# Preln attention and mixture of experts on one core: GpSimd adds the spread maxima to the four copied score blocks instead of VectorE

## The chip, the cores and the metric

The kernel runs on one core of one Trainium2 chip. The core has five engines with a queue of instructions each: TensorE (PE), VectorE (DVE), ScalarE (ACT), GpSimd (POOL) and SyncE (SP). They run beside each other and meet at semaphores. The metric is the device time of one execution in microseconds.

## The reference

Four sequences of 1024 tokens of width 128 pass through two blocks, each normalised first and added back. All is float32.

```
x = x + attention(layernorm(x))      # scores = (h*w_lhs) @ (h*w_rhs)^T, softmax over t, times h
x = x + moe(layernorm(x))            # 8 experts, hidden 512, the best 2 of each token

scores = jnp.einsum('nsd,ntd->nst', lhs, rhs)
attn = jax.nn.softmax(scores, axis=2)
out = jnp.einsum('nst,ntd->nsd', attn, x)
...
logits = xf @ router_w.T
topk_probs, topk_idx = jax.lax.top_k(jax.nn.softmax(logits), 2)
h = gelu(x @ w_fc[e] + b_fc[e]);  y = sum_e gate_e * (h @ w_proj[e] + b_proj[e])
```

## The kernel before

**Attention.** The batches b = 0 to 3 go one after the other; a batch has two units of 512 tokens (unit u = 2b and 2b + 1). Scores come in 16 blocks of 128 rows by 512 columns: 8 in FIRST (rows 0 to 3 of 128, both column halves) and 8 in SECOND (rows 4 to 7). The score matrix is symmetric, so the maxima of its rows are those of its columns too. The four blocks of FIRST with column half 1 (n = 1, 3, 5, 7) can pass the exponent only when the second unit's maxima are known; ScalarE copies them from PSUM into `again` in SBUF (`keep_again`, L891). VectorE takes the maximum of each row (`row_max`, L1347).

**The exponents.** The negated row maxima are turned into a row (`turn_negs`, `keep_rows`), and TensorE adds them to a score block in PSUM with a product of ones (`shift_scores`, L1059). ScalarE then writes `prob` = exp of the block: `exponent(b, n)`, n = 0 to 15 (L895). Exponents 0 to 11 read PSUM. Exponents 12 to 15 read `again` in SBUF; for them the maxima are spread into `bank[1]` (`spread_rows`, L1062), and VectorE adds that bank to each of the four blocks (`shift_again`, L1355). `attend(b, n)` multiplies `prob` with h.

**The end of a batch, engine by engine.** The order of each queue is written out by hand.
- ScalarE, behind `keep_rows(2b+1)`: exponents 8, 9, then `high_parts(2b+2)` (hT_hi and q_hi of the next batch, L884 and L885), exponents 10, 11, 12, then `high_parts(2b+3)`, exponents 13 to 15.
- VectorE: `add_attention(2b)`, `shift_again` of blocks 0 and 1, `split_h2(2b-1)` (L1411), `low_parts(2b+2)`, `shift_again` of blocks 2 and 3, `low_parts(2b+3)`, then `find_slots(b-1)` (L1482), which gives every token of the last batch its slot and sets `meta_made`. In batch 3 there are no low parts.
- TensorE: `attend(b, 8..10)`, `turn_h(2b+3)`, `attend(b, 11)`; at the next batch's head `score`, `attend(b, 12)`, and `route` (L1075), which waits for `low_parts(2b+3)`.
- GpSimd: the scatters of tokens to their experts' slots (`dispatch`, L753), paced by exponents and maxima of later batches, small steps of the norms, and the power of the gates (`gate_powers`, L764). The scatters of batch b - 1 wait for `meta_made`. In batch 0 it also reduces the weights' peaks over the partitions (L830).

**FFN.** Behind the attention, 40 tiles of 256 slots go through the experts; tables of tiles (`make_table`, on VectorE) say what a tile holds, and SyncE loads the tiles of the second group when the second table and the scatters of batch 2 are there.

Of the kernel before, what the change touches and what calls it, by code (L numbers as in the profile page):

```python
# [8 lines left out]
P = 128  # L9
# [13 lines left out]
def preln_attention_moe(nc, x, w_lhs, w_rhs, router_wT, w_fc, b_fc, w_proj, b_proj, out):  # L23
# [13 lines left out]
    BT = NT // B  # L37
# [31 lines left out]
    with ExitStack() as ctx:  # L69
# [25 lines left out]


        again = sb("again", [P, TU, HALF], F32)

        neg_piece = sb("neg_piece", [P, 2, TU, 2], F32)
        neg_max = sb("neg_max", [P, 2, TU], F32)  # L100
# [154 lines left out]
        rows_made = sem("rows_made")  # L255
        again_kept = sem("again_kept")
        rows_spread = sem("rows_spread")
        again_shifted = sem("again_shifted")
        shifted = sem("shifted")
        exp_made = sem("exp_made")  # L260
# [407 lines left out]
        def _(pool):  # L668
# [95 lines left out]
            def gate_powers(b):  # L764
# [3 lines left out]
                    pool.wait_ge(slots_made, 4 * b)  # L768
                pool.tensor_tensor(gate2[:, :], euler[:, :], gap[:, :], ALU.pow).then_inc(gate_exp, 1)

# [26 lines left out]
            for b in range(B):  # L800
                if b == 1:
                    for i in range(3):
                        low_part(i)
                if b >= 2:
                    dispatch_max(b - 2)
                    dispatch_next(b - 2, 0)
                if b >= 1:
                    scale_ln2(2 * b - 1)
                if b == 1:
                    for i in range(3, EMPTY_PIECES):  # L810
                        low_part(i)
                    clear_empty()
                    for half in range(2):
                        store_empty(half)
                if b == 2:
                    for i in range(EMPTY_PIECES, PIECES):
                        low_part(i)
                if b >= 2:
                    dispatch_next(b - 2, 1)
                if b >= 1:  # L820
                    gate_powers(b - 1)
                if b >= 1 and b + 1 < B:
                    dispatch_own(b - 1, 0)
                if b == B - 1:

                    for i in range(2):
                        dispatch(b - 1, i)
                if b == 0:
                    pool.wait_ge(peak_made, 1)
                    pool.partition_all_reduce(peaks[:, :], peak[:, :], P, RMAX).then_inc(peaks_made, 1)  # L830
                if b + 2 < B:
                    scale(2 * b + 4)
                    scale(2 * b + 5)
                scale_ln2(2 * b)
                if b >= 1 and b + 1 < B:
                    dispatch_own(b - 1, 1)
# [32 lines left out]
        def _(act):  # L869
# [17 lines left out]
            def keep_rows(u):  # L887
                act.wait_ge(neg_turned, u + 1)
                act.activation(neg_rows[:, :], bank[0][:, :], ACT.Copy).then_inc(rows_made, 1)

            def keep_again(b, r):  # L891
                act.wait_ge(max_made, maxed_at(b, 2 * r + 1))
# [46 lines left out]
            for b in range(B):  # L939
# [35 lines left out]
                for n in range(BT, EXPS):  # L975
                    if n == BT + 2 and b + 1 < B:
                        high_parts(2 * b + 2)
                    if n == BT + 5 and b + 1 < B:
                        high_parts(2 * b + 3)
                    exponent(b, n)  # L980
            for t in range(TU):
                make_h2(2 * B - 2, t)
            high_h2(2 * B - 2)
# [39 lines left out]
        def _(pe):  # L1023
# [74 lines left out]
            for b in range(B):  # L1098
# [16 lines left out]
                    pe.wait_ge(exp_made, exp_at(b - 1, 9))  # L1115
                score(b, 2)
                if b >= 1:
                    pe.wait_ge(again_shifted, TU * b)
                score(b, 3)
                if b >= 1:  # L1120
                    pe.wait_ge(exp_made, exp_at(b - 1, 10))
# [148 lines left out]
        def _(dve):  # L1270
# [81 lines left out]
                    dve.wait_ge(scored, scored_at(b, n))  # L1352
                dve.tensor_reduce(neg_piece[:, r // TU, r % TU, c:c + 1], block_bank(n), AX_X, ALU.max, negate=True).then_inc(max_made, 1)  # L1353

            def shift_again(b, r):  # L1355
                dve.wait_ge(rows_spread, b + 1)
                dve.wait_ge(again_kept, TU * b + r + 1)
                dve.tensor_tensor(again[:, r, :], again[:, r, :], bank[1][:, :], ALU.add).then_inc(again_shifted, 1)

            def join_max(u):  # L1360
                b, half = divmod(u, 2)
                dve.wait_ge(max_made, maxed_at(b, (7, 15)[half]))
# [156 lines left out]
            for b in range(B):  # L1519
# [69 lines left out]
                    take_spread(2 * b + 2)  # L1589
                    take_spread(2 * b + 3)  # L1590
                add_attention(2 * b)
                for r in (0, 1):
                    shift_again(b, r)
                if b >= 1:
                    split_h2(2 * b - 1)
                if b + 1 < B:
                    low_parts(2 * b + 2)
                for r in (2, 3):
                    shift_again(b, r)
                if b + 1 < B:  # L1600
                    low_parts(2 * b + 3)
                if b == 0:
# [136 lines left out]
```

## Time and profile before

| | us |
|---|---|
| runs | 344.12, 347.89, 348.38 |
| median | 347.89 |
| profiled execution | 344.44 |
| its span | 342.6 |
| TensorE busy | 282.7 |
| VectorE busy | 226.3 |
| ScalarE busy | 196.9 |
| GpSimd busy | 186.1 |

The span goes from the first to the last instruction of the core; the execution's own time lies around it. Busy time says how long an engine worked, not that the end waited for it.

### The profile page before, as it was taken

How to read it: one execution, taken by the hardware profiler on the slowest of the kernel's cores; microseconds unless marked ns; L12 is line 12 of the kernel's file. 1: busy time of each engine (PE TensorE's matmuls, PEld its weight loads, DVE VectorE, ACT ScalarE, POOL GpSimd, SP SyncE). 2: the span in 40 equal slices, each digit the busy share in tenths (PEclk: the TensorE clock that was granted, in tenths of full speed). 3: DMA queues.
4: the chain of work that ended last, by engine and by line, in shares of the span. 5: the costliest groups of instructions: out<-in, count | busy, mean ns of one | idle time of the engine just before them, and what ended most of it. 6: DMA issues, size and time to landing. Idle time of an engine off the chain costs nothing.

```text
span 342.6 us, 7934 instructions
## 1 busy us (share of the span) xinstructions
PE 282.7 (83%) x2200; PEld 251.4 (73%) x2201; DVE 226.3 (66%) x906; ACT 196.9 (57%) x397; POOL 186.1 (54%) x242
## 2 busy tenths in 40 slices
PE   1589999899989999989198799999999999995000
PEld 0377987688859887878068699999999999995000
DVE  3765689797888877879877878444444545444055
ACT  3427276796269745445459467677686767762000
POOL 7300006264478837771778777777775656557300
PEclk9998999999999999999769999999999999999555
DMA  6940000003001001100251252433332231111398
GB/s 207 423 169 2 1 1 2 1 2 126 18 24 56 27 8 41 56 33 9 72 136 48 81 136 72 116 98 103 94 98 68 88 85 55 41 48 47 82 352 331
DMA packets 17157, 29.63 MB, mean 86 GB/s; under 512 B 3809, under 2 KB 13025, under 8 KB 16865
## 3 DMA queue, kind: packets, MB, share of 16 engines
q1 hardware_dynamic: 12224, 18.54, 17.2%
q0 software_dynamic: 4896, 10.66, 9.3%
q8 instruction: 17, 0.28, 0.4%
q14 instruction: 20, 0.16, 0.2%
HBM read 16.44 MB, written 12.75 MB: 85 GB/s over the span
## 4 chain that ended last, share of the span: by engine, by line
PE 60%; DVE 16%; issue 9%; DMA 6%; POOL 5%; SPq 1%; ACT 1%; POOLq 0%; DVEq 0%; ACTq 0%
PE av_ps L1248 17%; PE av_ps L1070 12%; PE sc_ps L1231 4%; PE sc_ps L1232 4%; PE sc_ps L1233 4%; DVE neg_piece L1353 4%; DMA raw_proj<-results 4%; POOL slots L761 3%; PE bank L1219 2%; PE sc_ps L1060 2%; DMA res<-in_x_dram 1%; PE bank L1049 1%; PE sc_ps L1047 1%; PE bank L1048 1%; POOL results L854 1%
## 5 line engine op out<-in xcount | busy, mean ns | idle before, releaser
L854 POOL DMA_INDIRECT results<-prob,result_row x80 | 76.7, 959 | 37.3 <-PE sc_ps L1233 18.4
L761 POOL DMA_INDIRECT slots<-stage,slot x64 | 62.9, 983 | 41.4 <-DVE stage L1504 21.9
L1248 PE MATMUL av_ps<-raw_proj,raw_fc 128*128 x640 | 78.2, 276 | 1.1 <-DVE h_all L1661 1.0
L1002 ACT ACTIVATE raw_fc<-sc_ps,bfc,scale_down 128x256 f32<-128x256 f32 x160 | 77.3, 572 | 2.3 <-PE sc_ps L1233 2.3
L1248 PEld LDWEIGHTS av_ps<-raw_proj,raw_fc 128*128 128x128 f32 x640 | 74.4, 192 | 2.5 <-issue 2.0
L1070 PE MATMUL av_ps<-h_all,prob 128*128 128x137 f32 x512 | 68.5, 282 | 1.3 <-ACT again L893 0.8
L1070 PEld LDWEIGHTS av_ps<-h_all,prob 128*128 128x128 f32 x512 | 65.0, 190 | 6.1 <-ACT again L893 2.2
L1661 DVE TENSOR_TENSOR h_all<-av_ps,bpr 128x256 f32<-128x256 f32 x40 | 17.0, 425 | 49.6 <-PE sc_ps L1233 46.9
L994 ACT ACTIVATE h_all<-bank 128x512 f16<-128x512 f16 x40 | 23.9, 598 | 40.6 <-PE sc_ps L1233 37.7
L1231 PE MATMUL sc_ps<-h_all,wfc_hi 128*128 128x256 f16 x160 | 44.7, 280 | 0.0
L1232 PE MATMUL sc_ps<-h_all,wfc_hi 128*128 128x256 f16 x160 | 44.6, 279 | 0.0
L1233 PE MATMUL sc_ps<-h_all,wfc_lo 128*128 128x256 f16 x160 | 44.6, 279 | 0.0
L1353 DVE TENSOR_REDUCE neg_piece<-bank 128x1 f32<-128x512 f32 x32 | 22.0, 688 | 14.0 <-PE bank L1049 8.0
L1219 PE MATMUL bank<-ident,slots_in 128*128 128x128 f16 x160 | 16.4, 228 | 10.5 <-DMA slots_in<-slots 10.4
L903 ACT ACTIVATE prob<-sc_ps 128x512 f32<-128x512 f32 x32 | 18.4, 599 | 10.6 <-PE sc_ps L1060 10.5
L893 ACT ACTIVATE again<-bank 128x512 f32<-128x512 f32 x16 | 9.5, 595 | 24.8 <-DVE neg_piece L1353 24.7
L1353 DVE TENSOR_REDUCE neg_piece<-sc_ps 128x1 f32<-128x512 f32 x32 | 21.7, 684 | 1.0 <-PE sc_ps L1049 0.9
L1668 DVE TENSOR_SCALAR prob<-h_all,row_gate 128x128 f32<-128x128 f32 x80 | 21.0, 349 | 1.4
L1219 PEld LDWEIGHTS bank<-ident,slots_in 128*128 128x128 f16 x160 | 12.5, 102 | 12.1 <-issue 7.4
L1231 PEld LDWEIGHTS sc_ps<-h_all,wfc_hi 128*128 x160 | 16.1, 100 | 2.4 <-issue 0.5
L1233 PEld LDWEIGHTS sc_ps<-h_all,wfc_lo 128*128 x160 | 16.0, 100 | 2.2
L913 ACT ACTIVATE h<-res,shift,rstd 128x128 f32<-128x128 f32 x32 | 14.2, 490 | 5.8 <-POOL shift L730 5.6
(182 smaller groups left out, 504.2 us busy)
## 6 DMA issues: line engine op xcount, KB each, us to landing
slots_in<-slots SPq DMA_DIRECT2D x40, 132.0 KB, 2.1
raw_fc<-in_w_fc_dram SPq DMA_DIRECT2D x1, 2048.0 KB, 11.2
raw_proj<-in_w_proj_dram SPq DMA_DIRECT2D x1, 2048.0 KB, 15.7
raw_fc<-results SPq DMA_DIRECT2D x2, 1024.0 KB, 7.0
raw_proj<-results SPq DMA_DIRECT2D x2, 1024.0 KB, 11.5
out_dram<-res SPq DMA_DIRECT2D x4, 512.0 KB, 5.1
res<-in_x_dram SPq DMA_DIRECT2D x3, 512.0 KB, 5.9
results<-prob,result_row POOLq DMA_INDIRECT x80, 2.2
```

The lines of the kernel that those rows point to most:

```text
L761: pool.indirect_dma_start(out=slots[:, :], out_offset=bass.IndirectOffsetOnAxis(ap=slot[:, n, k:k + 1], axis=0), in_=stage[:, b % 2, t, :] ...
L854: pool.indirect_dma_start(out=results[:, :], out_offset=bass.IndirectOffsetOnAxis(ap=result_row[a][:, h:h + 1], axis=0), in_=gated[a][h], ...
L994: act.activation(xT[:, a % NH, :], bank[a % 2][:, :].bitcast(F16)[:, 0:2 * W], ACT.Copy).then_inc(xT_made, 1)
L1002: ins = act.activation(hid[:, a % NH, c, :], up_ps(a, c), ACT.Gelu_apprx_tanh, bias=bfc[:, e, c:c + 1], scale=scale_down[:, 0:1])
L1070: mm = pe.matmul(att[:, t, 0:AUG], probT[:, m % RING, t * P:(t + 1) * P], h_aug[:, b % 2, exp_rows(n), :], start=(n % BT == 0 and t % 2 == ...
L1219: mm = pe.transpose(o[:, part * W + h * P:part * W + (h + 1) * P], x, ident16[:, :])
L1231: pe.matmul(o, wfc_hi[:, e, w], xT[:, a % NH, 0:W], start=True, stop=False, skip_group_check=True)
L1232: pe.matmul(o, wfc_hi[:, e, w], xT[:, a % NH, W:2 * W], start=False, stop=False, skip_group_check=True)
L1233: mm = pe.matmul(o, wfc_lo[:, e, w], xT[:, a % NH, 0:W], start=False, stop=True, skip_group_check=True)
L1248: mm = pe.matmul(o, hid[:, a % NH, c, s], wpr[:, e, c, :], start=(c == 0 and h == 0), stop=(c == HC - 1), skip_group_check=True)
L1353: dve.tensor_reduce(neg_piece[:, r // TU, r % TU, c:c + 1], block_bank(n), AX_X, ALU.max, negate=True).then_inc(max_made, 1)
L1668: ins = dve.tensor_scalar(gated[k % NR][h], biased[:, a % NH, h, :], row_gate[:, a, h:h + 1], None, ALU.mult)
```

## The change

ScalarE copies the bank with the spread maxima into `neg_spread` in SBUF, right behind exponent 8. GpSimd then adds it to the four blocks of `again`, one instruction each. VectorE's four adds are gone. TensorE's score 3 of the next batch, which overwrites the bank, waits for the copy (`spread_kept`) in place of the adds. In GpSimd's queue the adds stand behind the gate powers and ahead of the scatters of the last batch; in batch 0 the all-reduce of the peaks is moved up, ahead of them.

```
+        neg_spread = sb("neg_spread", [P, HALF], F32)
...
+            def shift_again(b):
+
+                pool.wait_ge(spread_kept, b + 1)
+                pool.wait_ge(again_kept, TU * (b + 1))
+                for r in range(TU):
+                    pool.tensor_tensor(again[:, r, :], again[:, r, :], neg_spread[:, :], ALU.add).then_inc(again_shifted, 1)
...
                 if b >= 1:
                     gate_powers(b - 1)
+                if b == 0:
+                    pool.wait_ge(peak_made, 1)
+                    pool.partition_all_reduce(peaks[:, :], peak[:, :], P, RMAX).then_inc(peaks_made, 1)
+                shift_again(b)
                 if b >= 1 and b + 1 < B:
                     dispatch_own(b - 1, 0)
...
+            def keep_spread(b):
+                act.wait_ge(rows_spread, b + 1)
+                if b >= 1:
+                    act.wait_ge(again_shifted, TU * b)
+                act.activation(neg_spread[:, :], bank[1][:, :], ACT.Copy).then_inc(spread_kept, 1)
...
                     exponent(b, n)
+                    if n == BT:
+                        keep_spread(b)
...
                 if b >= 1:
-                    pe.wait_ge(again_shifted, TU * b)
+                    pe.wait_ge(spread_kept, b)
                 score(b, 3)
...
-            def shift_again(b, r):
-                dve.wait_ge(rows_spread, b + 1)
-                dve.wait_ge(again_kept, TU * b + r + 1)
-                dve.tensor_tensor(again[:, r, :], again[:, r, :], bank[1][:, :], ALU.add).then_inc(again_shifted, 1)
...
                 add_attention(2 * b)
-                for r in (0, 1):
-                    shift_again(b, r)
                 if b >= 1:
                     split_h2(2 * b - 1)
                 if b + 1 < B:
                     low_parts(2 * b + 2)
-                for r in (2, 3):
-                    shift_again(b, r)
```

GpSimd's queue in the changed kernel, from batch 0's end: L834 is the all-reduce, an ISA row loads GpSimd's program, L779 are the adds, L711 to L719 the steps of the norm.

```order
L834 ISA
L834 ISA peaks<-peak 128x1
L779 ISA
L779 TENSOR_TENSOR again<-again,neg_spread 128x512 x4
L711 TENSOR_SCALAR neg_mean<-moments 128x4
```

Before, the program that the all-reduce needed gave way to the usual one ahead of L711's counterpart; now it does so ahead of the adds.

GpSimd's queue in the changed kernel at the end of batch 2: L764 are scatters, L738 low parts of weights, L772 the gate power.

```order
L738 TENSOR_TENSOR wfc_lo<-raw_fc,wfc_hi 128x512 x3
L764 DMA slots<-stage,slot 32768x132 x4
L772 TENSOR_TENSOR gate<-euler,gap 128x8
L779 TENSOR_TENSOR again<-again,neg_spread 128x512 x4
L764 DMA slots<-stage,slot 32768x132 x2
```

The adds stand between the gate power and the scatters of batch 1, where nothing stood.

VectorE's queue at the end of batch 3, before: L1384 ends `add_attention(6)`, L1416 is `split_h2(5)`, L1486 to L1492 begin `find_slots(2)`.

```order
L1384 TENSOR_TENSOR lg_part<-av_ps,inv_sum 128x32
L1358 TENSOR_TENSOR again<-again,bank 128x512 x2
L1416 TENSOR_TENSOR stage<-h,stage 128x4x128
L1358 TENSOR_TENSOR again<-again,bank 128x512 x2
L1486 TENSOR_TENSOR pick<-pick,rank 128x64 x2
L1489 TENSOR_REDUCE slot_f<-pick 128x8 x2
L1492 CAST slot<-slot_f 128x16
```

The two rows of L1358 are what leaves this queue; the others keep their order.

## Rows read from the trace of the kernel before

**Rows 1.** The chain that ended last, share of the span by engine.

```profile
PE 60%; DVE 16%; issue 9%; DMA 6%; POOL 5%; SPq 1%; ACT 1%; POOLq 0%; DVEq 0%; ACTq 0%
```

**Rows 2.** VectorE in time, batch 2's end: start, us, operation, [idle before <-releaser].

```profile
123.68 0.69 DVE L1304 TENSOR_TENSOR hT_lo<-bank,hT_hi 128x512 fp32r<-128x512 f32 x1 [1.01 <-ACT q_hi L885]
```

**Rows 3.** ScalarE in time, batch 2's end: exponent 12 and high_parts(5).

```profile
120.64 0.66 ACT L903 ACTIVATE prob<-again 128x512 f32<-128x512 f32 x1
122.40 0.60 ACT L884 ACTIVATE hT_hi<-bank 128x512 fp32r<-128x512 f32 x1 [1.10 <-PE bank L1031]
```

**Rows 4.** TensorE in time, batch 2's end: turn_h(5) and the head of route(3).

```profile
121.74 0.63 PE L1031 MATMUL bank<-ident,h_all 128*128 128x128 f32 x4 [0.17 <-issue]
...
125.29 0.25 PE L1081 MATMUL bank<-rw_parts,hT_hi 128*128 128x16 f32 x1 [0.34 <-DVE q_lo L1305]
```

**Rows 5.** VectorE's adds as a group: count | busy us, mean ns | idle before.

```profile
L1358 DVE TENSOR_TENSOR again<-again,bank 128x512 f32<-128x512 f32 x16 | 10.2, 679 | 0.0
```

**Rows 6.** The chain of waits in time, batch 3's end to the second table: start, us.

```profile
157.34 1.20 DVE again L1358 x2
...
159.22 0.04 DVE slot L1492
...
160.04 0.18 DVE stage L1504
...
161.00 0.58 POOL slots L761
...
180.97 1.69 POOL gate L769
...
192.68 0.18 DVE tile_start L527
```

**Rows 7.** ScalarE in time, batch 3: exponents 8 to 11 as one row.

```profile
154.35 2.07 ACT L903 ACTIVATE prob<-sc_ps 128x512 f32<-128x512 f32 x4 [0.59 <-PE sc_ps L1060]
```

**Rows 8.** GpSimd's operations of 128x512 as groups: busy us, mean ns.

```profile
L735 POOL TENSOR_TENSOR wfc_lo<-raw_fc,wfc_hi 128x512 f16<-128x512 f32 x8 | 9.2, 1165 | 0.0
...
L694 POOL MEMSET neg_cols<- 128x512 f32 x1 | 0.5, 518 | 0.0
```

**Rows 9.** GpSimd in time: two subtractions in a row in batch 1.

```profile
72.23 2.33 POOL L735 TENSOR_TENSOR wfc_lo<-raw_fc,wfc_hi 128x512 f16<-128x512 f32 x2
```

**Rows 10.** GpSimd in time: behind the all-reduce, and around the gate powers of three batches.

```profile
52.77 0.20 POOL L708 TENSOR_SCALAR neg_mean<-moments 128x4 f32<-128x4 f32 x1 [11.54 <-DVE moments L1284]
...
78.97 1.68 POOL L769 TENSOR_TENSOR gate<-euler,gap 128x8 f32<-128x8 f32 x1
...
120.09 1.67 POOL L769 TENSOR_TENSOR gate<-euler,gap 128x8 f32<-128x8 f32 x1
127.51 1.03 POOL L761 DMA_INDIRECT slots<-stage,slot  x1 [5.74 <-DVE stage L1504]
...
152.72 1.67 POOL L769 TENSOR_TENSOR gate<-euler,gap 128x8 f32<-128x8 f32 x1 [0.86 <-DVE gap L1472]
```

**Rows 11.** ScalarE in time, batch 1: exponents 8 and 12.

```profile
79.75 0.60 ACT L903 ACTIVATE prob<-sc_ps 128x512 f32<-128x512 f32 x1 [0.59 <-PE sc_ps L1060]
...
83.16 0.66 ACT L903 ACTIVATE prob<-again 128x512 f32<-128x512 f32 x1
```

**Rows 12.** Line 708, GpSimd's sequencer: ns min/median/max, start; the program loaded behind the all-reduce.

```profile
L708 POOLq MODIFY_POOL_CONFIG  x2: 83/83/83, 41.2 to 41.2; - x2
```

**Rows 13.** ScalarE in time, batch 0: exponent 12 and high_parts(3).

```profile
46.25 0.66 ACT L903 ACTIVATE prob<-again 128x512 f32<-128x512 f32 x1
47.79 0.60 ACT L884 ACTIVATE hT_hi<-bank 128x512 fp32r<-128x512 f32 x1 [0.88 <-PE bank L1031]
```

**Rows 14.** VectorE in time, batch 1: operations with two SBUF inputs, alone and beside the subtractions.

```profile
66.99 0.22 DVE L1445 TENSOR_TENSOR pick<-lg,best 128x64 f32<-128x64 f32 x1
...
72.50 0.97 DVE L1445 TENSOR_TENSOR pick<-lg,best 128x64 f32<-128x64 f32 x1
...
74.00 0.65 DVE L1448 SCALAR_TENSOR_TENSOR pick<-pick,expert_id 128x64 f32<-128x64 f32 x1
```

More of the change, by code:

```diff
@@ L257, in preln_attention_moe @@
         rows_spread = sem("rows_spread")
+        spread_kept = sem("spread_kept")
         again_shifted = sem("again_shifted")
@@ L827, in _ @@
                         dispatch(b - 1, i)
-                if b == 0:
-                    pool.wait_ge(peak_made, 1)
-                    pool.partition_all_reduce(peaks[:, :], peak[:, :], P, RMAX).then_inc(peaks_made, 1)
                 if b + 2 < B:
```

## The prediction

> **What bounds the kernel now.** I read the chain of waits first: which engine's work ended last, stage by stage. In the whole span TensorE holds 60% of it, VectorE 16%, GpSimd 5% [rows 1], so an edit of VectorE's work pays only where VectorE is a link. The change touches the four ends of the attention batches, so I then read those ends engine by engine.
>
> At the ends of batches 0 to 2 VectorE is not the link. In batch 2 it waits 1.01 us for ScalarE's q_hi before the low parts of unit 5 [rows 2], ScalarE waited 1.10 us for TensorE's transposes [rows 3], and TensorE itself waited only 0.17 us before them [rows 4]. Batches 0 and 1 repeat this. The four adds are 16 x 679 ns = 10.9 us, 10.2 us without their overlaps [rows 5], mostly in time that VectorE would wait away anyway.
>
> In batch 3 VectorE is the link: the chain runs through the adds, the split of h2 and find_slots (157.34 to 160.04), then the scatters of GpSimd from 161.00 in one queue to its power at 180.97, VectorE's routing and the second table (192.68) [rows 6]. What moves the scatter at 161.00 moves the end; TensorE's FFN then follows.
>
> **The change part by part.** *Removed from VectorE:* in batches 0 to 2 at most the 0.17 us wait per end [rows 4]; I count 0, because the new copy costs ScalarE about as much: one spacing of its exponents, (2.07 - 0.60)/3 = 0.49 us [rows 7], of which its present wait for TensorE takes most. In batch 3 VectorE is freed by 2 x 1.2 = 2.4 us [rows 6], so its routing could be ready at 160.2 - 2.4 = 157.8.
>
> *Added to GpSimd:* four adds of 128x512 per batch. No such all-f32 add stands in this trace. The nearest row is GpSimd's subtraction of the same shape at 1165 ns, with 2 bytes less on one input and on the output [rows 8]; two of them in a row took 2.33 us [rows 9]. Lower bound: a memset of the shape, 518 ns [rows 8]. Upper: the subtraction scaled by bytes per element, 12 against 8, 1.16 x 1.5 = 1.74 us. I take 1.16, the same number of elements and of inputs: four are 4.5 us where VectorE took 2.4.
>
> *Added wait, ScalarE:* exponent 12 reads the first block, and it stands ahead of high_parts(2b+3) in ScalarE's queue, on which VectorE's low parts, TensorE's route and the next batch's scores depend. So the first add's end matters in each batch, the others little.
> - Batch 1: GpSimd is free at 78.97 + 1.68 = 80.65 [rows 10]; the copy follows exponent 8 (79.75) by one spacing and ends at 80.85, the first add at 82.1; exponent 12 started at 83.16 [rows 11]. No cost; up to 1 us more would still be covered.
> - Batch 2: GpSimd's queue is full. The gate power runs from 120.09 to 121.76 [rows 10], and the adds now stand behind it. First add 121.76 to 122.92; exponent 12 at about 123.0 where it was 120.64; the copy to hT_hi one spacing (0.49) and a margin later, at 123.5, where it was 122.40 [rows 3]. **+1.1 us.** TensorE's route, which already waits for q_lo [rows 4], takes it in full, and with it batch 3. With 0.52 us per add it is +0.5, with 1.74 +1.7.
> - Batch 0: the adds stand behind the all-reduce of the peaks, moved ahead of them, and behind the reloading of GpSimd's program after it. That reload shows 83 ns of its sequencer [rows 12], and nothing of what it delays: the next instruction started at 52.77, having waited for VectorE [rows 10]. So the price lies between nothing (adds from 44.0, first one done at 45.2, ahead of exponent 12 at 46.25) and an add that starts only at 52.77, when the copy to hT_hi would start at 52.77 + 1.16 + 0.6 = 54.5 for 47.79 [rows 13]: 0 to +6.7 us. I take 0, the only row that there is, and keep the end for the range.
>
> *Queue passed, GpSimd:* the scatters behind the adds. In batches 1 and 2 the next scatter waits for VectorE's stage anyway, 5.74 us in batch 2 [rows 10]: no cost. In batch 3 it does not hide. GpSimd is free at 154.4 [rows 10], the copy follows exponent 8 (154.35) by one spacing and ends at 155.45 [rows 7], so four adds end at about 160.0. If that were all, the scatter would go out 0.79 us later, the gap that it has now behind VectorE's last step (160.04 + 0.18 to 161.00 [rows 6]), at 160.8: -0.2 us.
>
> But the two engines disturb each other. While GpSimd ran two subtractions from 72.23 to 74.56 [rows 9], VectorE's compare of two SBUF inputs took 0.97 us where it takes 0.22, and its next such operation 0.65; each ended as one subtraction ended [rows 14]. So a VectorE operation with two SBUF inputs waits for the current GpSimd operation and then goes ahead of the next. In batch 3 the split of h2 has two SBUF inputs, and so have the two multiplies of find_slots. They alternate with the adds: add 1 to 156.66, split to 157.25, add 2 to 158.4, multiply, add 3 to 159.6, multiply, add 4 to 160.85, then the cast and what is left, 160.2 - 159.22 = 1.0 us [rows 6], to 161.85. The scatter follows 0.79 us behind, at 162.6. If the split comes first, 162.3. **+1.4 us**, bounds -0.2 and +1.65.
>
> The Trainium skill (SBUF — State Buffer, section "Who interferes with whom") says that a VectorE instruction with two SBUF inputs, or one in a 2-port mode such as a cast or copy, contends with a GpSimd instruction that reads SBUF, and that the second to start waits for the whole of the first. The stalls of rows 14 agree; it speaks against this change, since GpSimd's adds both read and write SBUF. By it the batch 3 term is +1.4, without it -0.2.
>
> **Sum:** 0 + 0 + 1.1 + 1.4 = +2.5 us. The profiled execution took 344.44 us, span 342.6 and 1.8 around it; it becomes 346.9. The three runs of before were 344.12, 347.89 and 348.38, so the profiled one stands by the lowest; on the median the same sum gives **350.4 us**. The changed kernel's runs may fall at either place, and the range has to hold both.
>
> **Rivals.**
> 1. *No alternation in batch 3* (VectorE's operations slip through ahead of the adds): 1.1 - 0.2 = +0.9: 345.3 by the profile, 348.8 by the median. For it: the split could start at 155.47, as soon as the adds. Against it: both long stalls in rows 14.
> 2. *A slow reload of GpSimd's program in batch 0* (this one ends slower). The adds stand directly behind it, and 11.54 us of waiting hid it before [rows 10]. The first add's start plus 1.75 is hT_hi's, 47.79 before [rows 13], so it costs from a start of 46.04 on. At the middle of its two ends (44.0 and 52.77), 48.4, it is +2.4, the sum +4.9, 352.8. Past 2% (+7 us) it needs 4.5 us of the path, a first add no sooner than 50.5; at its bound the sum is 9.2, 357.1. For it: nothing in the trace excludes it. Against it: the one row that it has is 83 ns [rows 12].
> 3. *Adds as cheap as a memset*: batch 2 +0.5; batch 3 ends its adds at 157.6, so VectorE's relief shows nearly whole, scatter near 159.0, -2.0: sum -1.5, 346.4. Against it: a subtraction has one more input than a memset and costs double [rows 8]. With 1.74 us adds: +1.7 and +4.1, sum +5.8, 353.7.
> 4. *The change doesn't shorten anything since the bank isn't what is waited for*: TensorE's wait for again_shifted before score 3 becomes one for the copy; no row shows TensorE waiting there, so it gives nothing in any case and is in the sum.
>
> On the reload, the Trainium skill (GPSIMD Engine Reference, section "Instruction dispatch") states that the first call to freshly loaded code pays about 6 us that no instruction shows. No run here shows it. By it, counted from the reload at 41.2, the first add would start at about 47.2 (an estimate from that page's figure), for +1.2 and a sum of +3.7.
>
> **How the numbers follow.** Forecast 0.45; rival 1 0.2; rival 2 within 2% 0.15, beyond it 0.08; quick adds 0.05, slow adds 0.07. The range runs from 344.3 (rival 1 at the lower place of the runs, less a bit for waits of 0.17 us that do go) to 355.0 (slow adds at the upper place, and the reload to about 4.5 us); the late reload and a fast surprise are left out. A difference of 2%, 7 us, is about what a measurement of this kernel can tell from no change. Nothing on the fast side reaches it, VectorE's whole relief being 2.4 us: faster 0.02. Slower needs the late reload, or slow adds with part of it: 0.11. Same 0.87.
>
> **What would show it.** Right: adds of about 1.16 us on GpSimd; in batch 2 the first starting as the gate power ends and hT_hi about 1.1 us later against its transposes; in batch 3 a long split and long multiplies on VectorE, and the first scatter about 8 us behind exponent 8 (6.65 before). Wrong: adds over 1.5 or under 0.8 us; a hole on GpSimd behind the all-reduce in batch 0; VectorE's find_slots in batch 3 at its usual length and done by 158.

## Result and the profile after

| | before | after |
|---|---|---|
| median of 10 runs each, us | 347.75 | 355.71 |
| lowest and highest | 343.94 to 348.66 | 351.64 to 356.57 |
| profiled execution, span | 344.44, 342.6 | 353.61, 351.8 |
| mean granted clock of it | 0.944 | 0.922 |

The change makes the kernel slower: ratio 1.0238, 95% interval 1.0182 to 1.0293; whether by more than 2% is open. The prediction was 350.4, with a range to 355.0. Executions of the kernel before lie at two places, a lower one (343 to 345, at a mean granted clock of 0.94) and an upper one (347 to 349, at 0.92 to 0.93); those of the changed kernel spread from 351.6 to 356.6 in the same way. Each profile here is one execution, so I compare profiles stage by stage.

The stages are cut at rows that every one of the kernels has. S0 goes from TensorE's first `route` product of batch 0 to the first gate power, S1 to S3 from one gate power to the next, S4 from the last gate power to ScalarE's last pass in the FFN (start to start, us):

```
kernel                          S0     S1     S2     S3     S4    span
before                        57.50  41.12  32.63  28.25 127.70  342.6
the change                    59.75  41.24  37.14  29.33 128.68  351.8
e1  batch 0 on VectorE        57.49  40.95  37.37  29.33 128.67  349.3
e2  batch 2 on VectorE        59.89  40.76  34.62  29.32 128.65  349.1
e3  batch 3 on VectorE        60.12  41.08  37.08  28.24 127.31  349.2
e4  change + products         60.16  41.24  33.80  29.36 128.89  349.6
e5  all-reduce last           63.99  41.27  37.07  29.34 128.66  356.4
e6  adds ahead of gate        57.64     75.47      29.36 128.77  347.7
e7  before, slots first       57.65  41.42  34.37  26.89 128.16  345.0
e8  batches 1, 2 + products   57.65  41.17  33.82  28.26 127.22  344.2
e9  before again              57.47  41.14  32.70  28.27 127.28  341.8
e10 before + products         57.59  41.29  33.42  28.24 127.84  344.1
e11 e7 + products             57.50  41.11  33.40  26.92 127.79  341.5
e12 the change again          61.40  41.14  37.16  29.33 128.68  353.7
e13 e4 + products, misplaced  60.27  40.74  35.33  29.35 130.58  352.8
e14 e7 + 3 products           57.67  41.37  32.75  26.91 129.17  344.2
e15 e4 + products in FFN      59.86  41.23  33.86  29.37 127.38  347.0
```

The change's loss of 9.2 us stands in four stages: 2.25 in S0, 4.5 in S2, 1.1 in S3, 1.0 in S4, and 0.4 behind them. S1, batch 1, loses 0.1.

**S0, batch 0.** GpSimd in time (start, us, operation, [idle before]), then the load in its sequencer (ns min/median/max, start), which answers to [rows 12]:

```profile
40.72 0.38 POOL L834 PARTITION_ALL_REDUCE peaks<-peak  x1 [26.47 <-DVE peak L1353]
48.00 4.96 POOL L779 TENSOR_TENSOR again<-again,neg_spread 128x512 f32<-128x512 f32 x4 [6.90 <-issue]
```

```profile
L779 POOLq MODIFY_POOL_CONFIG  x2: 83/83/83, 41.1 to 41.1; - x2
```

Behind the all-reduce GpSimd shows nothing for 6.90 us, and waits for nothing that the profile shows. Before, its next instruction came at 52.77 anyway [rows 10]. ScalarE in time, answering to [rows 13]:

```profile
49.31 0.63 ACT L920 ACTIVATE prob<-again 128x512 f32<-128x512 f32 x1 [2.99 <-POOL again L779]
49.85 0.58 ACT L895 ACTIVATE hT_hi<-bank 128x512 fp32r<-128x512 f32 x1
```

Exponent 12 waits 2.99 us for the first add, and the copy to hT_hi is 2.06 us later than 47.79 (2.19 counted from S0's start, which lies 0.13 earlier). TensorE then waits 1.52 us at batch 1's `route`, 0.36 before.

**The adds as a group** (count | busy us, mean ns | idle before), for [rows 5]. Four undisturbed ones take 4.96 us, 1.24 each; in batches 1 and 3 they take 5.46.

```profile
L779 POOL TENSOR_TENSOR again<-again,neg_spread 128x512 f32<-128x512 f32 x16 | 20.8, 1328 | 8.3 <-issue 6.9
```

**S2, batch 2's end.** ScalarE and TensorE in time, for [rows 3, 4]:

```profile
125.28 0.63 ACT L920 ACTIVATE prob<-again 128x512 f32<-128x512 f32 x1 [2.19 <-POOL again L779]
125.82 0.58 ACT L895 ACTIVATE hT_hi<-bank 128x512 fp32r<-128x512 f32 x1
```

```profile
128.69 0.25 PE L1100 MATMUL bank<-rw_parts,hT_hi 128*128 128x16 f32 x1 [1.52 <-DVE q_lo L1324]
```

The gate power stands 2.24 us later than before, by S0 and S1; hT_hi is 3.42 later, `route` 3.40. So the adds behind the gate power cost 1.2 us here, and TensorE waits 1.52 for 0.34. Then comes what no step of mine had. TensorE in windows of one us of the changed kernel (length, busy (count), granted clock, DMA share, GB/s):

```profile
129.00:130.00 1.00, 1.00 (x11) 0.96 0.00 0
130.00:131.00 1.00, 1.00 (x7) 0.50 0.00 0
...
135.00:136.00 1.00, 1.00 (x4) 0.50 0.03 4
136.00:137.00 1.00, 1.00 (x4) 0.62 0.00 0
```

For 6.8 us behind that wait the granted clock is at its lower level (1.2 GHz), where the profile of before has 1.00 (2.4 GHz) throughout. TensorE is busy in all of it: this stretch bounds batch 3's head, and the other 3.3 us of S2 go here, as e4 shows below. Before, in the same view:

```profile
130.00:131.00 1.00, 1.00 (x7) 1.00 0.23 72
131.00:132.00 1.00, 1.00 (x10) 1.00 0.00 0
```

**S3, batch 3.** VectorE, then GpSimd, in time, for [rows 6]:

```profile
162.21 0.68 DVE L1430 TENSOR_TENSOR stage<-h,stage 128x512 f16<-128x512 f32 x1
162.81 2.53 DVE L1500 TENSOR_TENSOR pick<-pick,rank 128x64 f32<-128x64 f32 x2
165.37 0.35 DVE L1503 TENSOR_REDUCE slot_f<-pick 128x8 f32<-128x64 f32 x2
165.75 0.77 DVE L1506 CAST slot<-slot_f 128x16 int32<-128x16 f32 x1
166.43 0.16 DVE L1508 TENSOR_SCALAR gate_sum<-gate 128x8 f32<-128x8 f32 x1
166.63 0.20 DVE L1512 RECIPROCAL stage<-gate_sum 128x8 f32<-128x8 f32 x1
166.87 0.89 DVE L1514 TENSOR_TENSOR stage<-stage,gate 128x8 f32<-128x8 f32 x1
```

```profile
162.26 5.46 POOL L779 TENSOR_TENSOR again<-again,neg_spread 128x512 f32<-128x512 f32 x4 [1.12 <-ACT neg_spread L906]
168.83 1.03 POOL L764 DMA_INDIRECT slots<-stage,slot  x1 [1.11 <-DVE stage L1518]
```

The split came first and at its usual length. Then two multiplies take 2.53 us, the cast 0.77 and a multiply of 8 columns 0.89, all beside GpSimd's adds. The scatter goes out 7.73 us behind exponent 8 (161.10), 6.65 before: 1.1 us.

**S4, the FFN's second group.** TensorE in time, then in windows of two us; it had just waited 2.15 us for the group's first rows, much as before (2.30):

```profile
203.72 0.40 PE L1238 MATMUL bank<-ident,slots_in 128*128 128x128 f16 x4 [2.15 <-DMA slots_in<-slots]
```

```profile
203.00:205.00 2.00, 1.26 (x12) 1.00 0.52 145
205.00:207.00 2.00, 2.00 (x12) 0.51 0.59 149
207.00:209.00 2.00, 2.00 (x15) 0.64 0.65 181
```

### The profile page after: what moved, and what is told of

The parts are those of the page before. It is cut to its first block, busy times and chain, and to the rows that moved or that the text cites. A ratio compares the mean times of both kernels' runs of the same rounds, so it can differ in the third digit from the quotient of the medians.

```text
span 351.8 us, 7929 instructions
## 1 busy us (share of the span) xinstructions
PE 289.3 (82%) x2200; PEld 257.7 (73%) x2201; DVE 221.2 (63%) x890; ACT 199.3 (57%) x401; POOL 207.4 (59%) x258
## 4 chain that ended last, share of the span: by engine, by line
PE 55%; issue 16%; DVE 12%; POOL 7%; DMA 6%; SPq 2%; ACT 1%; POOLq 0%; DVEq 0%; ACTq 0%
PE av_ps L1267 17%; PE av_ps L1089 9%; PE sc_ps L1250 4%; PE sc_ps L1252 4%; PE sc_ps L1251 4%; DMA raw_proj<-results 3%; DVE neg_piece L1372 3%; POOL slots L764 3%; PE bank L1238 2%; PE bank L1066 2%; PE bank L1068 2%; PE bank L1067 2%; DMA res<-in_x_dram 1%; POOL results L865 1%; PE sc_ps L1066 1%
## 5 line engine op out<-in xcount | busy, mean ns | idle before, releaser
L1267 PE MATMUL av_ps<-raw_proj,raw_fc 128*128 x640 | 79.5, 279 | 0.9 <-DVE h_all L1671 0.9
L764 POOL DMA_INDIRECT slots<-stage,slot x64 | 63.4, 990 | 26.6 <-issue 17.0
L1267 PEld LDWEIGHTS av_ps<-raw_proj,raw_fc 128*128 128x128 f32 x640 | 75.8, 195 | 2.2 <-issue 1.6
L1089 PE MATMUL av_ps<-h_all,prob 128*128 128x137 f32 x512 | 70.8, 288 | 1.3 <-ACT prob L920 0.7
L1089 PEld LDWEIGHTS av_ps<-h_all,prob 128*128 128x128 f32 x512 | 66.5, 194 | 6.7 <-DVE res L1395 1.9
L779 POOL TENSOR_TENSOR again<-again,neg_spread 128x512 f32<-128x512 f32 x16 | 20.8, 1328 | 8.3 <-issue 6.9
L1678 DVE TENSOR_SCALAR prob<-h_all,row_gate 128x128 f32<-128x128 f32 x80 | 21.1, 351 | 1.4
```

The source lines that it names most:

```text
L764: pool.indirect_dma_start(out=slots[:, :], out_offset=bass.IndirectOffsetOnAxis(ap=slot[:, n, k:k + 1], axis=0), in_=stage[:, b % 2, t, :] ...
L1089: mm = pe.matmul(att[:, t, 0:AUG], probT[:, m % RING, t * P:(t + 1) * P], h_aug[:, b % 2, exp_rows(n), :], start=(n % BT == 0 and t % 2 == ...
L1267: mm = pe.matmul(o, hid[:, a % NH, c, s], wpr[:, e, c, :], start=(c == 0 and h == 0), stop=(c == HC - 1), skip_group_check=True)
L1678: ins = dve.tensor_scalar(gated[k % NR][h], biased[:, a % NH, h, :], row_gate[:, a, h:h + 1], None, ALU.mult)
```

## The experiments

The theory, T, was this list of places. Its rival R: 1.3 us on GpSimd for 0.68 on VectorE costs evenly in every batch. Its rival C: the clock has nothing to do with the wait.

**One batch back on VectorE: e1 (batch 0), e2 (batch 2), e3 (batch 3).**

```
+POOLED = (1, 2, 3)          # e1; (0, 1, 3) in e2, (0, 1, 2) in e3
 def shift_again(b):         # GpSimd; keep_spread on ScalarE likewise
+    if b not in POOLED: return
+ VectorE: the old shift_again for the other batch, in its old places
```

> The change in batches 1 to 3 only; batch 0's four adds are VectorE's again, from the bank, as before. Theory T (the time went in five places: a 6.9 us hole on GpSimd behind the all-reduce +2.2, the adds behind the gate power in batch 2 +1.2, TensorE's clock at 0.50 after that wait +3.3, VectorE's slow split in batch 3 +1.1, the clock in FFN's second group +1.4): exponent 12 of batch 0 starts at about 46.3 in place of 49.3, the row maximum that follows at 54.6 and not 56.7, no stretch at 0.50 around 55 to 58, and the kernel is 2.2 us faster than the whole change; batches 2 and 3 keep their losses. Rival R (no single place: adds of 1.3 us on GpSimd instead of 0.68 us on VectorE cost some 2.3 us in each batch): also about 2.3 us faster, but then batches 1 to 3 show about equal losses of 2.3 us each against the kernel before, batch 1 too.

Measured: 351.75 us, ratio to the kernel before 1.0142 (1.0080 to 1.0204). S0 is 57.49, all of its 2.25 us back; exponent 12 is in time, and the clock stays at 1.00 at batch 1's head:

```profile
46.16 0.66 ACT L928 ACTIVATE prob<-again 128x512 f32<-128x512 f32 x1
```

S2, S3 and S4 keep their losses and S1 has none, which is against R.

> The change in batches 0, 1 and 3; batch 2's four adds are VectorE's again, from the bank. T: TensorE's wait of 1.5 us at batch 3's transposed products goes, the granted clock stays at 1.00 from 129 to 136, the way from batch 2's exponent 12 to the gate power behind batch 2's scores is as long as before: 1.2 + 3.3 = 4.5 us faster than the whole change, up to 5.9 if the clock in FFN's second group (0.66 in one stretch of 5 us) hangs on the same delay. R: about 2.3 us faster, as each other batch. Rival C (the fall of the clock is no consequence of the wait but falls in any run as often): 1.2 us faster, with the clock at 0.50 somewhere in batch 3's head all the same.

Measured: 351.18, 1.0143 (1.0078 to 1.0208). TensorE waits 0.35 us at `route` and the clock is 1.00 from 129 to 137, as T expected and C did not. But S2 came down by 2.5 us, not 4.5, and S4 not at all. S1 came down by 0.5, so the two together are 1.5 us short of T's 4.5. Ahead of batch 2's adds VectorE lost 1.3 us of its own: GpSimd's three subtractions (3.40 us from 113.97) began 0.3 us ahead of two multiplies of its routing, which took 1.77 us for 0.44 in e4, and TensorE waited 1.25 us for `taken`. In e4 the first of the two began 0.5 us ahead of the subtractions (114.42, 114.96), and it took 0.21. VectorE in time in e2:

```profile
114.28 0.94 DVE L1480 SCALAR_TENSOR_TENSOR pick<-pick,expert_id 128x64 f32<-128x64 f32 x1
115.25 0.22 DVE L1484 TENSOR_REDUCE first_id<-pick 128x8 f32<-128x64 f32 x1
115.50 0.83 DVE L1487 TENSOR_TENSOR pick<-pick,first_id 128x64 f32<-128x64 f32 x1
```

e13's profile has the same (0.92 and 0.83, subtractions 0.3 us ahead). It is read from these traces and was not tried by itself.

> The change in batches 0 to 2; batch 3's four adds are VectorE's again, from the bank. T: VectorE's split and find_slots at their usual length, the first scatter 6.65 us behind exponent 8 of batch 3 in place of 7.73: 1.1 us faster than the whole change. R: 2.3 us faster. If only the way in which VectorE and GpSimd alternate is to blame and the place of the adds in VectorE's order costs as much, 0.

Measured: 351.45, 1.0163 (1.0092 to 1.0233). S3 is 28.24, its 1.1 us back. S4 came back too, 127.31, with the clock at 1.00 behind the same wait of 2.16 us; T had not tied the two. It is no proof by itself, as S4 varies by 0.4 between executions of the kernel before (127.70, and 127.28 in e9).

**The all-reduce behind the adds: e5.**

```
-    if b == 0: pool.wait_ge(peak_made, 1); pool.partition_all_reduce(...)
     shift_again(b)
+    if b == 0: pool.wait_ge(peak_made, 1); pool.partition_all_reduce(...)
```

> The whole change, with GpSimd's all-reduce of the peaks behind batch 0's four adds, not ahead of them. Theory T (the 6.9 us hole is a change of GpSimd's program that the all-reduce brings): the first add starts at about 43.9, as soon as the spread maxima are copied, and exponent 12 at about 45.5 to 46.3; the all-reduce is done by about 49.3 at the soonest and the scales behind it at 49.5 to 56.5, for 52.4 in the whole change. If VectorE, which takes the scales in order, isn't held up: 2.2 us faster than the whole change; if the hole now lies ahead of the all-reduce, VectorE stands for 3 to 4 us and the gain is gone. Rival H (the hole is work of the all-reduce that its row doesn't show, whatever stands behind it): the adds as early as under T, and the scales no sooner than some 7 us behind the all-reduce's start, 56. Rival S (the hole belongs to the first adds after a long pause of GpSimd, 26 us here): the hole stays ahead of the first add, which starts at about 48, and nothing is gained.

Measured: 357.38, 1.0284 (1.0199 to 1.0368). S0 is 63.99, 4.2 us more than in the change. GpSimd, then VectorE, in time:

```profile
44.47 4.96 POOL L779 TENSOR_TENSOR again<-again,neg_spread 128x512 f32<-128x512 f32 x4 [30.53 <-ACT neg_spread L906]
55.00 0.38 POOL L835 PARTITION_ALL_REDUCE peaks<-peak  x1 [5.57 <-issue]
62.40 0.19 POOL L711 TENSOR_SCALAR neg_mean<-moments 128x4 f32<-128x4 f32 x1 [7.03 <-issue]
```

```profile
55.41 0.15 DVE L1359 TENSOR_SCALAR peaks<-peaks 128x1 f32<-128x1 f32 x1 [4.47 <-POOL peaks L835]
```

The adds start as soon as their input is there, so S falls. VectorE takes the result 0.03 us behind the all-reduce's end, so the all-reduce has no hidden work left then, and H falls. In this kernel the hole stands wherever GpSimd goes from one program to the other: 5.57 us on the way in, which in the change the wait of 26.47 covers (the load's row stands at 14.2 there), and 7.03 on the way back. This order pays the way in, with VectorE's 4.47, where T had the gain gone and no loss; the clock was at 0.50 from 52.9 to 63.1 as well.

**Spare products in TensorE's wait: e4, and e10 on the kernel before.**

```
     attend(b - 1, 12)
+    pe.wait_ge(spread_kept, b)        # e10: again_shifted, TU * b, and only b == 3
+    for _ in range(6 if b != 2 else 0):
+        pe.matmul(bank[1], q_hi[...128 columns], hT_hi[...512 columns])
     parts_made(2 * b + 1)
```

> The whole change, and six spare products of 128x512 on TensorE (some 1.3 us; their results are used by nothing) at the head of batches 1 and 3, in the place where TensorE waits for the low parts. The delays of the adds stay as they are. T: the wait of 1.5 us at batch 3's head is filled for the most part, the granted clock stays at 1.00 from 129 to 136, and 3.3 us come back, up to 4.7 with FFN's second group, although exponent 12 and the low parts are as late as in the whole change. Rival C (the clock doesn't hang on that wait): the clock falls to 0.50 there as before, and the time is that of the whole change or up to 1 us more, for the spare products.

Measured: 350.75, 1.0110 (1.0045 to 1.0175). TensorE in windows, from the second row on where the changed kernel has 0.50:

```profile
129.00:130.00 1.00, 0.87 (x6) 1.00 0.00 0
130.00:131.00 1.00, 1.00 (x11) 1.00 0.00 0
...
135.00:136.00 1.00, 1.00 (x9) 1.00 0.20 68
```

S2 is 33.80: 3.3 us back, though the adds are as late as in the change. What is left over the kernel before, 1.17, is their direct price. C is out: filling the wait keeps the clock at batch 3's head.

**The adds ahead of the gate power: e6.**

```
+    if b == 2: shift_again(b)
     if b >= 1: gate_powers(b - 1)
+    if b != 2: shift_again(b)         # batch 0 on VectorE
```

> The change in batches 1 to 3 only (batch 0 on VectorE), and in batch 2 GpSimd's four adds stand ahead of its gate power (1.67 us) and not behind it. T: in batch 2 the adds start as soon as the copy of the spread maxima is there, exponent 12 and the transposed products of batch 3's second half are on time, no wait of 1.5 us, no fall of the clock behind it: 4.5 us less than with batch 0 alone undone (351.8), 347.3; the gate power is 5 us late and, unless VectorE's find_slots needs its result sooner, costs nothing. Rival C (the clock falls there anyway): 350.6. Rival G (the gates are then what VectorE waits for): find_slots of that batch and its first scatter come 2 to 5 us later, 350 to 352.

Measured: 348.48, 1.0041 (0.9996 to 1.0086). The gate power moved, so S1 and S2 stand together: 75.47, for 73.75 before and 78.38 in the change. TensorE waits 0.35 us, so the 1.2 of the adds is gone; but the clock falls, for half as long:

```profile
128.00:129.00 1.00, 1.00 (x10) 0.91 0.00 0
129.00:130.00 1.00, 1.00 (x4) 0.50 0.00 0
...
132.00:133.00 1.00, 1.00 (x5) 0.88 0.20 68
```

It is neither T's 347.3 nor C's 350.6, and G fell: the first scatter behind batch 2's gate power comes 11.21 us behind exponent 8, for 11.90 in e1. So T fell in one point: the wait isn't all that lets the clock fall there. T2 is the theory on which the next runs were made: at batch 3's head the clock falls in many executions, the kernel before's too, for one such stretch, and the wait makes it two.

> The kernel before, unchanged, profiled once more, since its runs fall at two places (343 to 345 at a granted clock of 0.94, and 347 to 349 at 0.92 to 0.93) and the profile on which the prediction rests is one at the faster place. If this execution is one at the slower place: theory T2 (the clock falls at batch 3's head in most executions of any of these kernels, for one stretch of 3.4 us without the wait and two with it) expects one stretch at 0.50 around 128 to 133 and the gate power behind batch 2's scores near 155 to 156, for 152.72 and for 159.47 with the change, so half of the 3.3 us is the kernel before's own. Theory T as it was (the clock falls there only behind the wait) expects the clock at 1.00 from 129 to 136 and the fall somewhere else. An execution at the faster place tells nothing new.

Measured: 343.62, an execution at the lower place, clock 1.00 throughout batch 3's head. It tells nothing new, except that stages of one kernel repeat to 0.1 us up to S3 and to 0.4 in S4. The other place is seen in e7, which is the kernel before up to batch 3's end:

```profile
129.00:130.00 1.00, 1.00 (x9) 0.67 0.00 0
130.00:131.00 1.00, 1.00 (x4) 0.50 0.20 68
131.00:132.00 1.00, 1.00 (x4) 0.50 0.16 46
132.00:133.00 1.00, 1.00 (x4) 0.63 0.14 38
```

Its S2 is 34.37, 1.74 us over the profile of before: one stretch, without any change.

> The kernel before with one edit: six spare products on TensorE at batch 3's head, whose results are used by nothing, in the place where it waits for the low parts. T2: batch 3's head keeps the clock at 1.00 in every execution, so the slower place of the runs moves down by about 1.7 us or vanishes: all runs between 344 and 346.5, median about 345, 2 to 3 us below the kernel before's 348. T as it was: nothing to mend there, the same two places as the kernel before, 344 and 348, perhaps 0.3 us later.

Measured: 345.82, 1.0020 (0.9978 to 1.0062) beside runs of the kernel before that happened to lie low (median 345.09). All ten runs lie between 344.97 and 346.14, where the kernel before's went from 342.94 to 348.51: the upper place is gone and the lower one 1 us up, since the products delay `route` there (S2 33.42). T2 holds; the gain in the median isn't shown. Over all profiles, batch 3's head has two stretches at 0.50 where TensorE waits 1.52 to 1.54 us at `route` (the change, e1, e3, e5, e12), one (e6, e7) or none (before, e2, e9) where it waits 0.34 to 0.36, and none in the seven with products there.

> The whole change, unchanged, profiled once more: its runs lie at 351.6 to 353.6 and at 354.6 to 356.6, and the first profile is at the faster place. If this one is at the slower place, T2 expects the direct terms as they were (the hole of 6.9 us in batch 0, TensorE's wait of 1.5 us at batch 3's head, the first scatter of batch 3 7.7 us behind exponent 8) and the rest in one more or a longer stretch at 0.50, most likely in FFN's groups or in batch 2; a theory by which a direct term grows (adds slower, a second hole) expects the same clock and a longer distance at that place.

Measured: 355.49. Every stage but S0 repeats the first profile to 0.1 us; S0 is 61.40, 1.65 more. No direct term grew (first add 48.40, TensorE's wait 1.52, scatter as late). The clock at batch 1's head stayed low for two stretches:

```profile
54.00:56.00 2.00, 2.00 (x11) 0.50 0.04 8
56.00:58.00 2.00, 2.00 (x10) 0.50 0.00 0
58.00:60.00 2.00, 2.00 (x7) 0.50 0.00 0
```

In the first profile it was low from 54.8 to 58.2 only, and that cost next to nothing: 2.19 of S0's 2.25 us were lost before it. I had looked for the fall in batch 2 or the FFN. That the wait of 1.52 us at this head is its cause isn't shown: e4, e13 and e15 fill that wait (0.12 to 0.15 us are left), and e6, e7, e8 and e14 have one of 0.34 to 0.36; all seven show one stretch there.

**What is left: e8.** Batches 0 and 3 on VectorE (POOLED = (1, 2)), six products at batch 3's head.

> The change in batches 1 and 2 alone, batches 0 and 3 on VectorE, and six spare products on TensorE at batch 3's head, whose results are used by nothing, in the place where it waits for the low parts. T is a sum, so it says what is left: the whole change's 9.2 us less 2.2 (batch 0), 3.3 (clock at batch 3's head), 1.1 (batch 3) and 1.4 (clock in FFN's second group) is 1.2, the adds behind the gate power: a profile 1.2 us longer than the kernel before's at an undisturbed clock, with that 1.2 between the gate powers of batches 1 and 2 and nowhere else. Rival R (adds on GpSimd cost evenly, 2.3 us a batch): 4.6 us.

Measured: 346.19, 0.9985 (0.9941 to 1.0029); S2 +1.19, and no other stage is longer by over 0.2. The sum closes, and R is out.

**The FFN's second group: e13, e15.**

```
+    if k == NB - 2:                       # e15; e13 two tiles later
+        pe.wait_ge(biased_made, NB - 5)
+        18 x pe.matmul(av_ps[:, 0, 256:512], wfc_hi[...128], wfc_hi[...256])
     turn_slots(k + 2, (a + 2) % NB)
```

> The whole change with spare products on TensorE, whose results are used by nothing, in two places: the six at the heads of batches 1 and 3, and 18 of 128x256 (some 2 us) between the FFN's first and second group, where TensorE waits 2.15 us for the next rows. The seven profiles of kernels with batch 3's adds on GpSimd all show one stretch of 3.4 us at 0.50 right behind that wait, the seven with them on VectorE none, though all wait as long. T3 (the wait lets the clock fall there, and where the kernel stands in its run decides whether it does): no stretch at 0.50 between 198 and 212, the way from the last gate power to the FFN's last tile 127.5 in place of 128.7, so 1.2 to 1.4 us less than with the six alone (350.75). Rival D (the fall comes from something else that batch 3's late adds bring, such as the FFN's start): the stretch at 0.50 stays, and the time is that of the six alone or a little more.

Measured: 352.71, 1.0198 (1.0102 to 1.0295). A miss of mine: the code turns tiles two ahead, so the products ran at 211.35, behind the wait, which stayed at 2.14 us, and the clock fell as before (0.50 in 204 to 206). They cost 1.7 us in S4. S1 and S2 together were also 1.0 us longer than in e4, with the meeting of subtractions and routing told under e2.

> The whole change with the spare products (results used by nothing) of the run before in their right places: six at the heads of batches 1 and 3, and the 18 of 128x256 ahead of the transposes of the FFN's ninth tile, which is where TensorE waits 2.15 us; in the run before they stood two tiles later, behind the wait. T3: no stretch at 0.50 between 198 and 212, from the last gate power to ScalarE's last pass 127.5 in place of 128.9, and 349.4 by the median for 350.75 with the six alone. Rival D: the stretch at 0.50 stays behind the filled wait, 350.7 to 351.5.

Measured: 349.45, 1.0111 (1.0011 to 1.0211). TensorE in time, then in windows:

```profile
198.50 2.14 PE L1278 MATMUL av_ps<-wfc_hi 128*128 128x256 f16 x18 [0.35 <-DVE h_all L1678]
```

```profile
200.00:202.00 2.00, 2.00 (x22) 1.00 0.53 145
202.00:204.00 2.00, 2.00 (x22) 1.00 0.57 162
204.00:206.00 2.00, 2.00 (x23) 1.00 0.72 174
```

S4 is 127.38, for 128.89 in e4. So the wait lets the clock fall, as T3 has it, and D is out. It does so in all eight profiles with batch 3's adds on GpSimd where the wait isn't filled, and in one (e14) of the eight others, though the wait is 2.13 to 2.30 us in all sixteen. They part by its place: it ends 19.0 to 20.3 us behind the clock's last rise to 1.00 (at 184.5 in the change, 178.0 before) in the nine, and 17.5 to 18.5 in the other seven. That fits the second half of T3, but no run moved the wait alone, so why it falls in some stays open.

With both places filled the span is 347.0, 4.4 over the kernel before: 2.25 in S0, 1.2 in S2, 1.1 in S3 make 4.55. These are the direct terms, without TensorE's clock at these two places; one stretch each at the heads of batches 1 and 2 (from 54.6 and 92.2) is left, as in the change, and costs little there (S1 is 0.1 over before).

**A faster order: e7, e11, e14,** on the kernel before.

```
+    if b == B - 1: split_h2(2 * b - 1); find_slots(b - 1)
     for r in (0, 1): shift_again(b, r)
```

> The kernel before, all adds on VectorE, with one edit: in batch 3 VectorE does the split and find_slots ahead of the four adds in place of behind and between them. T (batch 3's first scatter waits for VectorE's order, and that way runs to the end): the first scatter at 158.6 for 161.0 and the whole some 2.2 us faster than the kernel before, as long as exponents 12 to 15, which wait for the later adds, don't hold up TensorE. Rival P: exponents 12 to 15 start some 2.5 us later and TensorE's last attention and with it the last rows of the batch come as much later: 0, or up to 1 us slower.

Measured: 346.13, 0.9960 (0.9914 to 1.0006). The first scatter comes 5.89 us behind its gate power, not 8.28 (161.92 - 156.03; 161.00 - 152.72 before): 2.4 us, as expected, of which 1.36 is left at the last gate power (S3). Exponent 12 comes 2.15 us later behind exponent 8 than before, and doesn't hold that up.

> Both edits on the kernel before: in batch 3 VectorE's split and find_slots ahead of its four adds, and the six spare products at batch 3's head. T2: the two gains don't touch each other, so 1.4 to 2 us less than with the spare products alone: about 343.5, the fastest of all. Rival: the first scatter's gain is taken back behind it by TensorE's clock in FFN's head, 345.

Measured: 344.66, 0.9961 (0.9916 to 1.0007), 342.95 to 346.55. S3 keeps the 1.3 us, S2 pays 0.8 for the products; the median is 1.16 us below e10's and doesn't reach T2's 343.5.

> The kernel before with the reordered slots of batch 3 and three spare products (not six) at batch 3's head, whose results are used by nothing. The six delayed batch 3's transposed products by some 0.8 us, since the kernel before waits only 0.34 us there. If three are enough to keep the clock: 0.4 us less than with six, 343.5 to 346, median 344.3. If they are too few: two places as in the kernel before, 342.9 and 346.5, with a stretch at 0.50 around 129 in the slower.

Measured: 344.74, 0.9987 (0.9944 to 1.0029), 343.78 to 346.01. Three products cost 0.1 us in S2 (32.75) and the clock stayed at 1.00 there; in the FFN it fell for another stretch from 197 (S4 129.17). All three are faster than the change; that they are faster than the kernel before isn't shown, as their intervals include 1.

## Why the prediction was wrong, by its steps

- **The step that failed first: batch 0.** "I take 0, the only row that there is": 83 ns of a sequencer is no price of what stands behind it. It was rival 2's mechanism, near the middle of its ends: first add at 48.00 (middle 48.4), +2.25 in S0 (rival: +2.4), and the hole was one of the signs of being wrong that I had named. e1 gives it all back. The Trainium skill (GPSIMD Engine Reference, section "Instruction dispatch") states some 6 us that no instruction shows for the first call to freshly loaded code; the holes here were 6.90, 5.57 and 7.03 us. The sentence that followed it had +1.2; that was a warning, and the sum didn't use it.
- **The term that was missing: TensorE's clock.** The sum held every product of TensorE at its length in the profile of before. In the profile, 3.3 us of S2 and 1.0 of S4 are products at 1.2 GHz. Shown for both by filling the wait (e4, e15).
- **The place of the runs.** I added one sum to the profile of before and to its median. The upper place of before already has one such stretch (e7: 1.74 us), and the change's own upper place has two at batch 1's head (e12, the one profile at it: 1.65 more). Against that place the change loses 8 us by the medians. An estimate of it is 4.55 direct, 1.65 in S0, 4.5 - 1.2 - 1.74 = 1.6 in S2, and 0.5 in S4 (128.68 against e7's 128.16), together 8.3. It rests on single profiles, with e7 for a kernel before at its upper place, and leaves out what lies ahead of S0: the first `route` product starts at 22.3 to 22.6 us in e6, e7, e13 and e14, whose executions lie near the top of their runs, and at 21.1 to 21.5 in before, e9 and the first profile of the change. So part of the distance between the places is there before any batch ends.
- **Batch 2, +1.1:** right in place, mechanism and size (1.17 to 1.23 in e4, e8, e15).
- **Batch 1, 0:** right, 0.1.
- **Batch 3, +1.4:** 1.1, right in mechanism, and near in size by two misses that work against each other. The order was the other one that I had named (the split first), and there were two more victims, a cast and a multiply of 8 columns. The four adds took 5.46 us for my 4.5, but the steps behind the multiplies ran beside the last of them, where I had put them behind it. The Trainium skill (SBUF — State Buffer, section "Who interferes with whom") has that contention; by it the term was +1.4, without it -0.2: the trace, with 1.1, agrees with the page.
- **Rivals 1 and 3** fell: VectorE's multiplies did wait for the adds, which were neither cheap nor 1.74 us. As rival 4 has it, the bank was not waited for, which changes no sum.

With 2.25 in place of 0, 1.2 and 1.1, the sum is 4.55, and 344.44 + 4.55 = 349.0 by the profile: e15's profiled execution took 348.85.

## What to carry to other kernels

Ask of an edit not only which wait grows on the path but what TensorE does in that wait: a wait of 1.5 us ahead of dense products cost 1.2 directly and 3.3 through the granted clock, and six useless products in it gave the 3.3 back. At another head of the same loop one fall cost next to nothing and two cost 1.65, so it has to be measured at each place. Behind an instruction of GpSimd that needs another program, expect a hole such as these, 5.6 us on the way in and 7 on the way back, and see what hides it before anything is moved beside it. Profile both kernels more than once, and cut the traces at the same instructions: most stages repeated to 0.1 us (S0 of e12 and S4 of e9 did not) where totals spread over 4.

## What the hardware showed that I had not expected

- GpSimd stood for 5.57 us ahead of the all-reduce and for 6.90 and 7.03 us behind it, with no row but 8 ns (ahead) and 83 ns (behind) of its sequencer.
- The granted clock fell to 0.50 behind waits of TensorE of 1.52 us (batch 3's head) and 2.15 us (FFN), while it was fully busy again; and in e6 and e7 with a wait of hardly more than 0.3 us in the microseconds before. Of the two kernels profiled twice, before had no fall in the attention behind 27.9 us either time, and the change fell at the same heads, once for longer.
- A VectorE multiply of 8 columns took 0.89 us for 0.18, a cast of 16 columns 0.77 for 0.17, and two multiplies of 64 columns 2.53 for 0.35 beside GpSimd's adds, while the split of 512 columns, which began just ahead of them, took its usual 0.68.
